# Order of the attention heads' two kinds in a two-layer sequence kernel: biased, plain, plain, biased instead of biased, plain in turn

### What does this kernel compute?

```python
def _mha(x, wq, wk, wv, wo, bias):
    ...
    scores = jnp.einsum('bqhd,bkhd->bhqk', q, k) / np.sqrt(dh) + bias
    a = jax.nn.softmax(scores, axis=-1)
    o = jnp.einsum('bhqk,bkhd->bqhd', a, v).reshape(b, s, dm)
    return o @ wo
...
grid_bias = -dist                      # dist = |i - j|
sem_bias = jnp.zeros((s, s), jnp.float32)
...
o1 = _mha(nx, grid_wq, grid_wk, grid_wv, grid_wo, gb)
o2 = _mha(nx, reg_wq, reg_wk, reg_wv, reg_wo, rb)
o3 = _mha(nx, ent_wq, ent_wk, ent_wv, ent_wo, eb)
o4 = _mha(nx, sem_wq, sem_wk, sem_wv, sem_wo, sb)
```

### Which lines change?

A table `KIND` gives the kind (0 biased, 1 plain) of each of four consecutive steps, and replaces `n % 2` wherever a step's kind is chosen: the queries, keys and v that are loaded, the slot of the output, the diagonal bias matmuls, and the constant bias rows of the four operand buffers. Which four heads and which batch a step takes (`n // 2`) is unchanged, so the counts of loads, matmuls and reductions are the same.

Before, step n and step n+2 were of one kind: in an even step both sides carried the diagonal bias, in an odd one neither. With the change they are of different kinds. In a cycle of four steps (16 quarters of four pairs of tiles), 14 quarters have the diagonal bias on one side, one (the last of a step of kind 0 before one of kind 1) on none, and one on both.

```diff
+KIND = (0, 1, 1, 0)
...
-                    src = qk_dram[u % 2][side].rearrange("n (p s) d j q -> n s (d j) p q", s=2)
+                    src = qk_dram[KIND[u]][side].rearrange("n (p s) d j q -> n s (d j) p q", s=2)
...
-                               vc[:, u % 2, bg].rearrange("p k (h c) -> p k h c", h=G)).then_inc(v_done[u], 1)
+                               vc[:, KIND[u], bg].rearrange("p k (h c) -> p k h c", h=G)).then_inc(v_done[u], 1)
...
-                        o_norm(n, (n + 1) % 2, (n + 1) // 2)
+                        o_norm(n, KIND[(n - 1) % 4], (n + 1) // 2)
...
-            o_norm(STEPS, 1, B * NG)
+            o_norm(STEPS, KIND[(STEPS - 1) % 4], B * NG)
...
-                                start=True, stop=u % 2 == 1)
-                if u % 2 == 1:
+                                start=True, stop=KIND[u] == 1)
+                if KIND[u] == 1:
                     ins.then_inc(sm["s_ready"], 1)
...
-                if step % 2 == 0:
+                if KIND[step % 4] == 0:
                     ins = pe.matmul(bank(s_bank(step, r))[:, P * q:P * (q + 1)],
                                     ident_h(half, f), diag_h(half, f),
                                     start=False, stop=f == 1)
...
-                if step % 2 == 0:
+                if KIND[step % 4] == 0:
                     ins = pe.matmul(bank(st_bank(step, kt, HEADS.index(h)))[:, P * kt:P * (kt + 1)],
                                     ident_h(half, f), diag_h(half, f), start=False, stop=f == 1)
...
-    for u in (0, 2):
+    for u in (0, 3):
         stk_c[:BIAS, u, 0] = kside[:, None, :]
         stk_c[:BIAS, u, 1] = qside[:, None, :]
```

More of the change, by code:

```diff
@@ L1135, in score_t @@
                 ins = pe.matmul(bank(st_bank(step, kt, pos)), stk[at:at + MROW + PARTS, u, 0, pair, P * kt:P * (kt + 1)],
-                                stk[at:at + MROW + PARTS, u, 1, pair, :], start=True, stop=u % 2 == 1)
-                if u % 2 == 1:
+                                stk[at:at + MROW + PARTS, u, 1, pair, :], start=True, stop=KIND[u] == 1)
+                if KIND[u] == 1:
                     ins.then_inc(sm["st_ready"], 1)
```

### What did one profiled run look like?

How to read it: one execution, slowest core, us unless ns; L and a number is a source line. 1 busy time by engine, 2 the same in 40 slices (tenths; PEclk the granted TensorE clock), 3 DMA queues, 4 the chain that set the end, 5 groups by cost and what they waited for, 6 DMA issues and landing times.

```text
span 304.3 us, 7112 instructions
## 1 busy us (share of the span) xinstructions
PE 286.2 (94%) x2783; PEld 151.2 (50%) x2783; DVE 235.3 (77%) x527; ACT 195.5 (64%) x375; POOL 96.1 (32%) x148
## 2 busy tenths in 40 slices
PE   8789998989999999999989999999998899998984
PEld 4456754523433434434424434434446767577773
DVE  3766696889899999899899899895306699666572
ACT  1585345878898898898888898889682421341401
POOL 4134111028777031051461962285000101203110
PEclk9999999999999999999999999999999999999998
DMA  7896954901101210110110110100000000000011
GB/s 247 209 301 200 367 177 136 280 4 56 56 25 32 57 52 5 56 54 3 56 53 3 56 55 10 48 4 0 3 0 2 0 3 0 0 3 0 0 37 36
DMA packets 17949, 20.41 MB, mean 67 GB/s; under 512 B 1942, under 2 KB 16858, under 8 KB 17502
## 3 DMA queue, kind: packets, MB, share of 16 engines
q1 hardware_dynamic: 17916, 19.96, 22.0%
HBM read 10.84 MB, written 6.82 MB: 58 GB/s over the span
## 4 chain that ended last, share of the span: by engine, by line
PE 69%; DVE 12%; ACT 8%; SPq 4%; issue 2%; DMA 2%; POOL 1%; POOLq 0%; ACTq 0%; DVEq 0%
PE ps L1159 20%; PE ps L1112 14%; PE ps L1135 6%; PE ps L1063 5%; ACT parts L555 3%; PE ps L1172 3%; SPq L269 3%; PE ps L1121 3%; PE ps L1144 2%; PE ps L1315 2%; PE ps L1250 2%; PE ps L1012 2%; DVE mneg L734 2%; DMA stk<-mrow 2%; PE ps L1046 2%
## 5 line engine op out<-in xcount | busy, mean ns | idle before, releaser
L734 DVE TENSOR_REDUCE mneg<-ps 128x1 f32<-128x512 f32 x256 | 159.8, 679 | 19.6 <-PE ps L1121 16.9
L555 ACT ACTIVATE parts<-ps 128x512 f32<-128x512 f32 x256 | 137.5, 592 | 27.5 <-PE ps L1144 15.0
L1135 PE MATMUL ps<-stk 63*128 63x512 bf16 x256 | 87.2, 384 | 1.2 <-ACT kv L535 0.7
L1112 PE MATMUL ps<-stk 60*128 60x512 bf16 x256 | 83.8, 383 | 3.4 <-DMA stk<-mrow 1.5
L1159 PE MATMUL ps<-parts,vb 128*32 128x256 f32 x1024 | 81.0, 391 | 0.2 <-ACT oev L546 0.2
L1112 PEld LDWEIGHTS ps<-stk 60*128 60x128 bf16 x256 | 21.1, 93 | 57.3 <-issue 27.2
L1144 PE MATMUL ps<-cb 64*128 64x128 bf16 x256 | 33.4, 215 | 0.0
L348 POOL CAST mprt<-mneg 128x16 bf16<-128x16 f32 x16 | 3.4, 213 | 92.5 <-DVE mneg L734 69.0
L1121 PE MATMUL ps<-cb 64*128 64x128 bf16 x256 | 32.1, 215 | 0.0
L1159 PEld LDWEIGHTS ps<-parts,vb 128*32 128x32 f32 x1024 | 20.6, 108 | 21.8 <-issue 9.7
L1135 PEld LDWEIGHTS ps<-stk 63*128 63x128 bf16 x256 | 22.4, 93 | 9.0 <-ACT parts L555 4.9
(11 more groups left out here) (162 smaller groups left out, 366.8 us busy)
## 6 DMA issues: line engine op xcount, KB each, us to landing
kv<-kv SPq DMA_DIRECT2D x2, 896.0 KB
stk<-qk_gk SPq DMA_DIRECT2D x16, 96.0 KB, 2.3
stk<-qk_gq SPq DMA_DIRECT2D x16, 96.0 KB, 2.3
stk<-qk_sk SPq DMA_DIRECT2D x16, 96.0 KB, 2.2
stk<-qk_sq SPq DMA_DIRECT2D x16, 96.0 KB, 2.3
stk<-mrow SPq DMA_DIRECT2D x64, 3.0 KB
wc<-pk_c SPq DMA_DIRECT2D x1, 1024.0 KB, 6.1
qk_gk<-parts SPq DMA_DIRECT2D x2, 384.0 KB, 3.8
```

The source lines that it names most:

```text
L555: act.activation(a_buf[:, (4 * n + kt) % A_BUFS, h, :], bank(st_bank(n, kt, pos)), ACT.Exp) \
L734: dve.tensor_reduce(mneg[:, step % 2, r:r + 1], bank(s_bank(step, r)), AX.X, ALU.max, negate=True) \
L1112: ins = pe.matmul(dst, stk[at:at + MROW, u, 1, pair, P * q:P * (q + 1)], stk[at:at + MROW, u, 0, pair, :], start=True, stop=u % 2 == 1)
L1135: ins = pe.matmul(bank(st_bank(step, kt, pos)), stk[at:at + MROW + PARTS, u, 0, pair, P * kt:P * (kt + 1)], stk[at:at + MROW + PARTS, u, 1 ...
```

### How fast was the old version?

| | |
|---|---|
| Time before, median of 3 runs | 307.31 us (307.1 to 308.54) |
| Profiled execution, its own time | 306.07 us |
| Span in the profile | 304.3 us |
| PE (TensorE matmul) busy | 286.2 us (94%) |
| DVE (VectorE) busy | 235.3 us (77%) |
| ACT (ScalarE) busy | 195.5 us (64%) |
| Granted TensorE clock, mean | 0.997 |
| Chain that ended last, by engine | PE 69%, DVE 12%, ACT 8% |

### What did the forecast say?

TensorE was taken to bound biased steps, VectorE plain ones. A gain of 3.1 us on TensorE's path, less about 1 us for VectorE's lack of slack, gave 305.2 us, range 302.8 to 307.6 us.

### What happened to the run time?

Slower: a run takes 0.65% more time than it did.

The changed kernel takes 308.57 us (median of 20 runs, 306.58 to 309.95); the kernel before, run with it, takes 306.6 us (20 runs, 305.29 to 308.54). The ratio is 1.0065, with a 95% interval of 1.0043 to 1.0086: slower by about 2 us.

A forecast was written before the change was run, and what follows sets the result against it.

The forecast's parts named there:

- Six groups of a biased step: Attention step 6: six groups each 0.11 us cheaper when mixed, 11.37 - 0.66, about 10.7 us for a mixed step.
- VectorE was taken for the limit: Plain step: row maxima without a gap, 0.607 us each, 9.7 us a step, while TensorE waits for banks.
- the 0.44 us that the forecast wanted back: Attention steps: mixing saves 0.22 us a step against the mean of 10.92 us, 3.1 us over 14 steps.
- About 1 us was taken off the gain: Mixed steps: about 1 us deducted, as VectorE has hardly any slack and its extra work is no longer hidden.
- A mixed group of two pairs: Last quarter of step 6, bias on one side: its two groups already take 1.22 and 1.23 us.
- The strongest way to the other side: VectorE sets mixed steps too, about 11.0 us or more each, about 309 us in all; chance of slower 0.10.
- The last step, biased now: Last attention step becomes biased; should cost little, as it has one side only; no size given.

### Why was the prediction wrong?

The forecast was 305.2 us, range 302.8 to 307.6 us, 2.1 us below the 307.31 us it started from; measured were 308.57 us against 306.6 us, slower by 0.65%.

**The main cause.** TensorE computes the scores in pairs of tiles, one tile with queries on partitions and one transposed, in opposite halves of the partitions. A pair that stands alone between two other products of TensorE costs as much with the diagonal bias on one side as on both: 0.43 us against 0.44 us, and 0.33 us with none. Three pairs of every step stand so. In the old order only biased steps paid there; in the new one nearly every step pays in full. The stretch with these pairs rose by 0.20 us a step, about 0.14 us of it by the pairs' own price; the group of three pairs, where mixing did help, gave 0.08 us back. With the bias left out at just these pairs, two steps fell by 0.35 us in the old order and by 0.67 us in the new one, and over the twelve middle steps (step 1 to step 13) the lead went from 1.41 us for the old order to 0.67 us for the new one. With the pairs always issued two by two, so that none stands alone, these twelve steps took 131.18 us in the old order and 131.02 us in the new.

How this comes about is read from the timeline. The two matmuls of a pair lie in different halves of the partitions and start together; the two diagonal matmuls of one side start 0.22 us later in one half, 0.06 us apart, and the next kind of product starts about 0.15 us after the start of the last of them. A lone pair therefore lasts as long as its busier half: 0.22 us of scores, 0.11 us of bias and about 0.1 us until the next product, whether or not the other half has bias as well. In a group of two pairs the halves change places, and each half gets one bias: at 128.75 us the first pair's bias and a score of the second pair start together. So the group costs the mean: 1.22 us against 1.34 us (bias on both sides) and 1.11 us (none), one product with v included. That the next product waits for both halves is what the timeline suggests; the Trainium skill, TensorEngine Tiling (Array Packing), section Tiling Modes, states that independent tiles run in parallel and that "Changing tiling mode (not just tile) drains the TensorE". The trace agrees with both: the two halves' matmuls of the lone pairs at 113.84, 125.89 and 126.50 us start within 0.01 us of each other, and the v product, which is cut by columns, starts only after both. That it is this drain, and not a fixed delay of the product, was not tried.

**Point by point.**

- Six groups of a biased step were to become 0.11 us cheaper once mixed, 0.66 us in all. This is the step that failed. The price was read from groups of two pairs and put on all six; but three of the nine stretches of a step hold a single pair, and those saved nothing (3.08 us for the three after, 3.03 us in biased steps before). The other four groups did get cheaper: 0.12 us for the three pairs, 0.12 us for the two pairs behind the lone ones, 0.21 us for the two groups of a first quarter, 0.45 us in all. Taken off the biased step's 11.37 us, that leaves 10.92 us, just the mean of the two old steps, and no gain. The timeline before gave a warning, not the price: it had lone pairs with bias on both sides and on none, but none with one side only, as the quarter with mixed bias has no lone pair.
- In the plain step VectorE was taken for the limit, with TensorE waiting for banks. Wrong in size. With row maxima over half of the keys, two steps of the old order fell only from 21.85 us to 21.72 us: about 0.13 us in two steps was all that a faster VectorE gave, against the 0.44 us that the forecast wanted back. A group of two pairs in a plain step already took TensorE's own 1.11 us. Ten reductions ran without a gap, but the same plain step goes on with VectorE waiting for TensorE (timeline of DVE, kernel before):

```profile
115.18 0.69 DVE L734 TENSOR_REDUCE mneg<-ps 128x1 f32<-128x512 f32 x1 [0.22 <-PE ps L1112]
```

TensorE did wait for banks in the plain step, but in part for ScalarE: with the maxima halved, a transposed score still started 0.27 us behind its partner, when the first exponential after ScalarE's copy of the outputs and maxima was done.

- About 1 us was taken off the gain because VectorE would be tight in the mixed steps. The size was fair: with the maxima halved two steps of the new order fell from 22.10 us to (154.17 - 66.56) / 4 = 21.90 us, 0.20 us, or about 1.4 us over 14 steps. The old order fell by 0.13 us in the same way, though, so this explains little of the difference between the two.
- A mixed group of two pairs was to take 1.22 us. Right, in most of them; it is simply the mean of 1.34 us and 1.11 us, so mixing alone wins nothing there.
- The strongest way to the other side was that VectorE sets the mixed steps, at about 11.0 us each and about 309 us in all. The time and the step came out so (11.03 us), but by luck, as the reason was another: with the maxima halved VectorE stood idle, and the new order was still 1.25 us behind in the middle steps.
- The last step, biased now, was to cost little. From step 13 to the last copy the new order takes 0.55 us more (32.49 us against 31.94 us). It lies in the last step: from its copy of the outputs to the last copy the new order takes 9.86 us, the old one 9.28 us. More than half of it goes with the lone pairs: with the bias left out there, the difference from step 13 on fell to 0.21 us (31.81 us against 31.60 us). With the pairs two by two it stayed (0.63 us).

What stays open is the 1.14 us between the two profiles ahead of the steps. Four float32 products took 5.18 us instead of 3.67 us there, at a mean granted clock of 0.85 instead of 1.00; TensorE had stood idle for 1.14 us just ahead of them in both. The change alters nothing ahead of the steps but the place of the constant bias rows and the order of the loads of two steps. Such a longer start also appears in two old-order runs of the experiments (first copy at 56.14 and 56.51 us, against 55.23 us), and a shorter one in a new-order run (54.33 us), so it is not counted as an effect.

### What carries over to other kernels?

Work that runs on one half of the array was free here only where the other half had as much to do before the next product that needs both; so count the busier half for each stretch between such products, and do not spread a price read from an even group over odd ones. Before moving work into an engine's waits, measure the waits: halve the work of the engine that is said to be waited for, and see how much the step falls. Here two steps fell by 0.6%, so evening out that wait had little to give; and a wait that still showed was for a third engine, ScalarE, whose work had not been counted.

### What was not expected of the hardware?

One side's diagonal bias, two matmuls of 128 columns, added 0.10 us to a lone pair, and the second side's added 0.01 us more; in groups of two pairs each side added about 0.11 us. By their records a matmul in one half did not wait for one issued before it in the other half: in the changed kernel the second transposed score (L1136) of a group started at about 106.86 us, ahead of the score issued before it (L1113, 106.98 us), whose half still had bias to do. And the time to step 0's copy, which the change hardly touches, lasted from 54.33 us to 56.51 us in the eight profiles of the two orders. The four with a mean granted clock of 0.84 to 0.86 between 10 and 20 us took 56.14 to 56.51 us; of the four at 1.00 three took 54.33 to 55.23 us, but one 56.30 us. So profiles are to be compared by stretch, not by span, where the question is one of 2 us.
